# A language-model layer on one core: a front with three sequences in flight, row-group scores, and experts that start on half the tokens

## What was changed

All bodies are unrolled; the gather takes its indices directly and is waited for in three groups of 6, 4 and 2 blocks. `sum_rows(n + 1)` stands in body n; `transpose_x2` and `router` of sequence n-2 stand there too. The host permutes the columns of Wv and the rows of Wo so that even heads come first. Instead of spreading, k is copied twice, with the odd or the even heads zeroed by a per-partition scale, and four heads of one parity are scored from four 32-row groups into four banks. `square` takes two banks at once. Units go (0,0), (1,0), (0,1), (1,1), then as before, and the hidden and output products of the first unit are placed between the last sequences' steps; the search begins in unit 2 instead of 1. VectorE instead of GpSimd makes the low weights of experts 0 and 1, and GpSimd's `pow` makes the last two second norms.

```diff
+ROW_GROUPS = ((0, 0, NG), (1, 0, 4), (1, 4, NG))
+UNIT_ORDER = ((0, 0), (1, 0), (0, 1), (1, 1)) + tuple((e, c) for e in range(2, EXPERTS) for c in range(PARTS))
+LATE = BATCH - 2
...
-        FIRST_SEARCH = 1
+        FIRST_SEARCH = 2
...
-            def gather(n, par):
-                nc.gpsimd.tensor_copy(
-                    index_b[:, par, :].rearrange("p (a k) -> p a k", a=HALVES),
-                    index[:, bass.ds(n * HALVES, HALVES), :]).then_inc(s["index_copied"], 1)
-                pool.wait_ge(s["index_copied"], n)
...
+            for n in range(1, BATCH):
+                if n >= 2:
+                    pool.wait_ge(s["sums_mm"], n - 1)
+                for row_group, (a, low, high) in enumerate(ROW_GROUPS):
+                    for k in range(low, high):
+                        nc.gpsimd.indirect_dma_start(
+                            rows[:, n % 2, a * NG + k, :], None, table,
+                            bass.IndirectOffsetOnAxis(ap=index[:, n * HALVES + a, k:k + 1], axis=0))\
+                            .then_inc(rows_landed[n % 2][row_group], 16)
...
+            for n in range(LATE, BATCH):
+                pool.wait_ge(s["stats2_ready"], n + 1)
+                nc.gpsimd.tensor_tensor(rstd[:, 1, :], vareps[:, 1, :], neg_half[:], ALU.pow)\
+                    .then_inc(s["std2_ready"], 1)
...
+            def square(n, i):
+                if n:
+                    act.wait_ge(s["o_mm"], 2 * (n - 1) + i // 2 + 1)
+                act.wait_ge(s["s_mm"], 2 * n + i // 2 + 1)
+                nc.scalar.activation(probs[:, i, :, :], psum[:, 4 + 2 * (i % 2):6 + 2 * (i % 2), 0:3 * P],
+                                     ACT.Square, bias=1.0, scale=0.25).then_inc(s["sq_ready"], 1)
...
+            def qk_copies(n):
                 act.wait_ge(s["qk_mm"], n + 1)
...
-                nc.scalar.activation(qk_hi[:], ps_qk, ACT.Copy).then_inc(s["qk_hi_ready"], 1)
...
+                nc.scalar.activation(qk[:, n % 2, 0, :], ps_qk[:, 0, :], ACT.Copy).then_inc(s["qk_ready"], 1)
+                for odd in range(2):
+                    nc.scalar.activation(qk[:, n % 2, 1 + odd, :], ps_qk[:, 1, :], ACT.Identity,
+                                         scale=head_mask[:, odd:odd + 1]).then_inc(s["qk_ready"], 1)
...
+            def sum_rows(n):
+                if n:
+                    pe.wait_ge(s["qk_ready"], 3 * n)
+                for group, (a, first, end) in enumerate(ROW_GROUPS):
+                    pe.wait_ge(rows_landed[n % 2][group], 16 * (end - first) * (n // 2 + 1))
+                    for k in range(first, end):
+                        ins = mm(ps_sums[:, half(a)], rows[:, n % 2, a * NG + k, :], gate_diag[:, a, k, :],
+                                 start=k == 0, stop=k == NG - 1)
+                ins.then_inc(s["sums_mm"], 1)
...
+            def scores(n, odd):
+
+                pe.wait_ge(s["qk_ready"], 3 * n + 2 + odd)
+                if 4 * n + 2 * odd:
+                    pe.wait_ge(s["sq_ready"], 4 * n + 2 * odd)
+                for second in range(2):
+                    for j in range(4):
+                        row = slice(32 * j, 32 * j + 32)
+                        q, k = qk[row, n % 2, 0, :], qk[row, n % 2, 1 + odd, :]
+                        bank = psum[:, 4 + j, :]
+                        if second:
+                            ins = mm(bank[:, P:2 * P], k[:, half(1)], q[:, half(1)], start=True, stop=True)
+                        else:
+                            mm(bank.rearrange("p (x q) -> p x q", q=P)[:, 0:3:2, :], k[:, half(0)], q,
+                               start=True, stop=True)
+                ins.then_inc(s["s_mm"], 1)
...
+            def body(n):
                 scores(n, 0)
+                if n + 1 < BATCH:
+                    sum_rows(n + 1)
+                if n >= 2:
+                    transpose_x2(n - 2)
+                if n + 1 == BATCH:
+                    hidden(0, 0)
+                if n:
                     transpose_o(n - 1)
+                if n + 1 < BATCH:
                     encode(n + 1)
                 scores(n, 1)
+                if n >= 2:
+                    router(n - 2)
+                if n:
                     transpose_y(n - 1)
+                attend(n, 0)
+                if n:
+                    output_project(n - 1)
+                if n + 1 < BATCH:
                     transpose_x(n + 1)
                     project(n + 1)
+                else:
+                    hidden(0, 1)
+                attend(n, 1)
...
             def tail_only():
 
+                transpose_x2(BATCH - 2)
                 transpose_o(BATCH - 1)
-                hidden(0, 1)
+                hidden(0, 2)
+                router(BATCH - 2)
                 transpose_y(BATCH - 1)
+                output(0, 0)
                 output_project(BATCH - 1)
-                hidden(0, 2)
+                hidden(0, 3)
+                output(0, 1)
                 transpose_x2(BATCH - 1)
-                hidden(0, 3)
+                hidden(1, 0)
+                output(0, 2)
                 router(BATCH - 1)
```

More of the change, by code:

```diff
@@ L206, in lm_layer @@
         ps_xt = psum[:, 0, 0:SEQ]
[L207 to L216, removed]
-        def ps_log(n):
[L220 to L234, removed]
+        ps_qk = halves(psum[:, 0, :])
+        ps_sums = psum[:, 0, 0:SEQ]
+        ps_h = halves(psum[:, 1, SEQ:2 * SEQ])
+        ps_v = halves(psum[:, 1, 0:SEQ])
+        ps_y = halves(psum[:, 2, 0:SEQ])
+        ps_x2 = psum[:, 2, 0:SEQ]
+        ps_o = psum[:, 3, :]
+        ps_u = psum[:, 3, :].rearrange("p (x c) -> p x c", c=2 * FEAT)
+        ps_yt = psum[:, 3, 0:SEQ]
+        ps_table = psum[0:BYTES, 7, 0:D]
+        def ps_log(n):
+            return psum[0:EXPERTS, 3 if n == BATCH - 1 else 2, 0:SEQ]
         ps_hid = [psum[:, 2 * pair:2 * pair + 2, :].rearrange("p b t -> p (b t)") for pair in (0, 3)]
@@ L275, in lm_layer @@
             "acc_ready", "low_ready", "last_half", "last_part", "fin_mm", "fin_ready", "stored")
-        sums_mm = [sem(f"sums_mm{a}") for a in range(HALVES)]
-        sums_ready = [sem(f"sums_ready{a}") for a in range(HALVES)]
-        rows_landed = [[sem(f"rows_landed{p}{a}") for a in range(HALVES)] for p in range(2)]
+        rows_landed = [[sem(f"rows_landed{p}{g}") for g in range(len(ROW_GROUPS))] for p in range(2)]
         w_landed = [sem(f"w_landed{p}") for p in range(2)]
@@ L300, in next, with steps @@
                 return self.n
-        LOOPED = (BATCH - 3) // 2
-        def steps(eng, front_only, body, tail_only):
+        def steps(front_only, body, tail_only):
             front_only()
[L309 to L314, removed]
+            for n in range(BATCH):
+                body(n)
             tail_only()
@@ L410, in _ @@
                                     base=P - NGRAMS[0], pattern=[[-1, NG]], channel_multiplier=-1)
+            nc.gpsimd.affine_select(out=blocks[:], in_=blocks[:], compare_op=ALU.is_ge, fill=0.0,
+                                    base=0, pattern=[[-FEAT, HEADS]], channel_multiplier=1)\
+                .then_inc(link.sem, 1)
+            pool.wait_ge(link.sem, link.next())
+            nc.gpsimd.affine_select(out=blocks[:], in_=blocks[:], compare_op=ALU.is_ge, fill=0.0,
+                                    base=FEAT - 1, pattern=[[FEAT, HEADS]], channel_multiplier=-1)
             nc.gpsimd.iota(marks[:, STEPS, :], pattern=[[1, CANDS + 1]], base=0, channel_multiplier=0)
@@ L413, in _ @@
                            allow_small_or_imprecise_dtypes=True).then_inc(s["masks"], 1)
-            def gather(n, par):
-                nc.gpsimd.tensor_copy(
-                    index_b[:, par, :].rearrange("p (a k) -> p a k", a=HALVES),
-                    index[:, bass.ds(n * HALVES, HALVES), :]).then_inc(s["index_copied"], 1)
-                pool.wait_ge(s["index_copied"], n)
[L420 to L427, removed]
             for group, ((first, end), _) in enumerate(HASH_GROUPS):
                 pool.wait_ge(s["index_ready"], group + 1)
-                for a in range(HALVES):
-                    for k in range(first, end):
+                for row_group, (a, low, high) in enumerate(ROW_GROUPS):
+                    for k in range(max(first, low), min(end, high)):
                         nc.gpsimd.indirect_dma_start(
@@ L436, in _ @@
                             bass.IndirectOffsetOnAxis(ap=index[:, a, k:k + 1], axis=0))\
[L437 to L443, removed]
+                            .then_inc(rows_landed[0][row_group], 16)
+            for n in range(1, BATCH):
+                if n >= 2:
+                    pool.wait_ge(s["sums_mm"], n - 1)
+                for row_group, (a, low, high) in enumerate(ROW_GROUPS):
+                    for k in range(low, high):
[3 more added lines that the diff above has]
+                            .then_inc(rows_landed[n % 2][row_group], 16)
             def low_weights(e):
@@ L551, in high_weights @@
                 if e >= 2:
```

(185 more changed lines are left out.)

298 lines of the change are left out of this document (121 added, 177 removed).

## What the kernel has to compute

```python
# tokens: byte embedding, and six rows of hashed n-gram tables per token
acc[:, :s-n+1] += ngram_emb[i][hash_n(x) % 25000] / n * sigmoid(gates[i])      # n = 3..8
h = concat([byte_emb[x], acc / 6]) @ W_enc.T + b_enc
# attention: phi(x) = [1, x/2, x*x/(4*sqrt 2), off-diagonal products/4], causal
q, k, v = (layernorm(h) @ W.T for W in (Wq, Wk, Wv))                           # 8 heads of 16
y = phi(q) . cumsum(phi(k) v) / (phi(q) . cumsum(phi(k)) + 1e-12)
h = h + y @ Wo.T
# experts: softmax over the tokens, top 1024 tokens for each expert
x2 = layernorm(h).reshape(2048, 128)
vals, idx = top_k(softmax(x2 @ Wr, axis=0).T, 1024)
out_e = gelu(x2[idx] @ W1[e] + b1[e]) @ W2[e] + b2[e]
h = h + scatter_add(vals * out_e)
```

## The kernel as it stood

| what | before |
|---|---|
| time, median of 3 runs | 375.57 us (375.09 to 375.63) |
| profiled execution: time / span | 374.34 us / 372.6 us |
| TensorE busy | 316.3 us (85%) |
| VectorE busy | 250.0 us (67%) |
| ScalarE busy | 235.4 us (63%) |
| GpSimd busy | 125.9 us (34%) |
| chain that ended last | PE 40%, POOL 21%, issue 15%, DVE 15%, ACT 7%, DMA 1% |

### One profiled run, no edit

How to read it: one execution, slowest core, us unless ns; L and a number is a source line. 1 busy time by engine, 2 the same in 40 slices (tenths; PEclk the granted TensorE clock), 3 DMA queues, 4 the chain that set the end, 5 groups by cost and what they waited for, 6 DMA issues and landing times.

```text
span 372.6 us, 5498 instructions
## 1 busy us (share of the span) xinstructions
PE 316.3 (85%) x1805; PEld 247.3 (66%) x1805; DVE 250.0 (67%) x654; ACT 235.4 (63%) x346; POOL 125.9 (34%) x152
## 2 busy tenths in 40 slices
PE   1076688997997959776799999999999999999994
PEld 0065576685776746554467777777877877777874
DVE  6913245573857695774268897886456699898893
ACT  1211435563654726559388988979988787877750
POOL 5777777777777791000000310402002030120000
PEclk9996989998999978999889999999999999999999
DMA  5511212121111221000000010100751333300003
GB/s 123 167 49 50 52 49 52 49 52 49 49 49 43 53 82 59 1 2 0 0 0 2 1 58 1 56 1 2 269 246 56 113 113 114 113 0 2 0 1 114
DMA packets 13690, 21.34 MB, mean 57 GB/s; under 512 B 2849, under 2 KB 10018, under 8 KB 12578
## 3 DMA queue, kind: packets, MB, share of 16 engines
q1 hardware_dynamic: 10594, 14.74, 11.9%
q0 software_dynamic: 3072, 6.30, 6.5%
HBM read 19.92 MB, written 1.11 MB: 56 GB/s over the span
## 4 chain that ended last, share of the span: by engine, by line
PE 40%; POOL 21%; issue 15%; DVE 15%; ACT 7%; DMA 1%; POOLq 0%; DVEq 0%; ACTq 0%
POOL arena L424 17%; PE psum L1190 11%; PE psum L1192 10%; PE psum L1191 10%; DVE hid_lo L878 4%; POOL arena L434 3%; ACT hid L609 3%; DVE hits L917 2%; ACT hid_hi L617 2%; DVE arena L798 1%; DVE acc L976 1%; PE psum L1115 1%; PE psum L1147 1%; DVE part L966 1%; PE psum L1069 1%
## 5 line engine op out<-in xcount | busy, mean ns | idle before, releaser
L878 DVE TENSOR_TENSOR hid_lo<-hid,hid_hi 128x1024 fp32r<-128x1024 f32 x64 | 81.2, 1272 | 30.5 <-ACT hid_hi L617 30.1
L424 POOL DMA_INDIRECT arena<-in_table,index_b x84 | 81.6, 971 | 29.1 <-issue 23.5
L609 ACT ACTIVATE hid<-psum,b 128x1024 f32<-128x1024 f32 x64 | 71.2, 1114 | 24.0 <-PE psum L1192 23.7
L617 ACT ACTIVATE hid_hi<-hid 128x1024 fp32r<-128x1024 f32 x64 | 67.7, 1059 | 1.7
L449 POOL TENSOR_TENSOR w_lo<-w_in,w_hi 128x512 fp32r<-128x512 f32 x8 | 12.4, 1550 | 165.9 <-ACT w_hi L555 165.8
L1190 PE MATMUL psum<-hid_hi,w_hi 128*128 128x512 f32 x128 | 52.1, 407 | 3.0 <-DVE hid_lo L878 1.8
L1190 PE MATMUL psum<-x_hi,w_hi 128*128 128x512 f32 x128 | 51.4, 402 | 3.1 <-ACT hid L609 3.1
L1069 PE MATMUL psum<-arena 128*128 128x128 f32 x192 | 30.8, 321 | 23.5 <-DMA arena<-in_table,index_b 12.9
L1192 PE MATMUL psum<-x_lo,w_hi 128*128 128x512 f32 x128 | 50.6, 395 | 0.0
L1191 PE MATMUL psum<-x_hi,w_lo 128*128 128x512 f32 x128 | 50.5, 395 | 0.0
L1192 PE MATMUL psum<-hid_lo,w_hi 128*128 128x512 f32 x128 | 50.2, 392 | 0.0
(11 more groups left out here) (171 smaller groups left out, 513.4 us busy)
## 6 DMA issues: line engine op xcount, KB each, us to landing
w_bc<-weights_scratch SPq DMA_DIRECT2D x8, 1024.0 KB, 4.8
w_in<-in_w SPq DMA_DIRECT2D x16, 256.0 KB, 3.1
arena<-in_table,index_b POOLq DMA_INDIRECT x84, 2.6
out<-w_bc SPq DMA_DIRECT2D x4, 256.0 KB, 2.3
w_bc<-in_x_flat SPq DMA_DIRECT2D x1, 512.0 KB, 5.7
arena<-in_table,index POOLq DMA_INDIRECT x12, 3.0
win_i<-in_windows SPq DMA_DIRECT2D x1, 64.0 KB, 1.8
encb<-in_enc_byte_t SPq DMA_DIRECT2D x1, 64.0 KB
```

The costliest lines, as they stand in the source:

```text
L424: nc.gpsimd.indirect_dma_start(rows[:, par, c, :], None, table, bass.IndirectOffsetOnAxis(ap=index_b[:, par, c:c + 1], axis=0))\
L609: nc.scalar.activation(hid[:, g % HID_SLOTS, :], ps_hid[g % 2], ACT.Gelu, bias=b1[:, u // PARTS, f:f + 1]).then_inc(s["hid_ready"], 1)
L617: nc.scalar.activation(hid_hi[:, f, :], hid[:, g % HID_SLOTS, :], ACT.Copy)\
L878: V.tensor_tensor(hid_lo[:, f, :], hid[:, g % HID_SLOTS, :], hid_hi[:, f, :].bitcast(F32), ALU.subtract).then_inc(s["low_ready"], 1)
```

## Measured

Change in run time: -3.4%.

| what | before | changed |
|---|---|---|
| time, median | 375.33 us (373.61 to 375.63, 4 runs) | 361.65 us (361.11 to 363.68, 4 runs) |
| ratio | | 0.9655, 95% interval 0.9605 to 0.9704 |
| span of the profiled execution | 372.6 us | 359.4 us |

The kernel is 3.5% faster by the ratio, which is that of the means; the medians lie 13.7 us apart, where 27 us were forecast.

What follows compares the result with a forecast made beforehand. GpSimd's indirect DMAs were taken to bound the kernel up to the last gather, TensorE from about 190 us. Gathers 6, drain 12 and expert start 9 made 27 us off 375.6: 348 us, range 337 to 364.

Steps and rivals of the forecast that it cites:

- the gathers: Gather phase: without the index copy, 15.0 us a sequence instead of 16.0; last rows at about 129 us, 6 us less.
- the drain after the last rows: From last rows' landing to last attention: one body of roughly 12 us falls away, 12 us less.
- the start of the experts: Last attention to full TensorE, 22 us before: shrinks as experts start on the first four sequences, 9 us less.
- The full stage keeps its length: Expert stage once TensorE is full, from about 190 us before: its length unchanged, no term added or taken off.
- The way of ending slower: Bodies' longer in-order chain takes over 20 us instead of fitting in 15: about 381 us; chance of slower 0.05.
- The search one unit later: Search in the expert units, starting a unit later: nothing taken off for it.

## Afterwards

### Why the forecast gain was twice the measured one: one term missing, two too large

**What made the outcome.** The expert stage is 256 groups of three matmuls in either kernel, counted from 0, and the lead is how much earlier the changed kernel starts the same group. The front hands over to the full expert stage (group 24) 20.6 us earlier, and 6.8 us of that are given back in one place, where expert 2's weights are late in the new order of the expert units. 20.6 less 7.4 (6.8 at this handover, 0.6 in the rest of the stage) is the 13.2 us between the profiled spans of 372.6 and 359.4 us. The forecast of 27 us less had 6 for the gathers, 12 for the drain after the last rows and 9 for the start of the experts; it lies 13.8 us above the 13.2: 7.4 in the expert stage, 3.3 in the gathers and 3.1 in the drain. With only the unit order put back the kernel took 356.0 us (ratio to before 0.953, interval 0.944 to 0.962), and with expert 2's weights in a buffer of their own, filled a unit earlier, 356.7 us (0.951, 0.944 to 0.959), against 361.7 us (0.966, 0.961 to 0.970) for the change. (The leads are from one execution of each kernel; the executions of the kernel before took from 371.9 to 376.9 us, so a microsecond or two of a difference between kernels can be chance.)

**"The full stage keeps its length": this is the step that failed, as a missing term of 6.8 us.** The forecast took nothing off or on after TensorE was full. The new order was in the diff, and so was the place of expert 2's weight copies: buffers alternate between two experts, so expert 2 can only be filled once expert 0 is finished. In the old order ScalarE copies its weights in the third unit for use in the fifth, in the new order late in the fourth. ScalarE's copies and 4.55 us of GpSimd subtraction don't fit into what is left of it. TensorE waited 4.2 us, and the granted clock fell to half during the wait (0.50 from 206.0 to 212.2 us), matmuls starting 0.43 us apart instead of 0.23 for about 5 us, which with the restart is the other 2.6 us. The order is not all of it: the buffers were free at 197.8 us and ScalarE began the copies at 201.9, behind four operations that its program puts first. Both kernels without the stall also copy a unit earlier, so whether earlier copies in the new order would have been enough stays open. The lead over the kernel before was 20.3 us at the 56th group of products, 13.5 us at the 64th and 13.2 us at the last. With the spare buffer it stayed between 17.6 and 18.0 us over the same stretch.

**Gathers, 6 us forecast, 2.7 us measured.** The forecast had the last rows landing at 134.9 us before, and the sums that waited for them started at 135.1; in the changed kernel it was 132.4 us, not 129. The step from one gather to the next was read rightly, 1.25 us, but single gathers of up to 1.3 us break it: the first gathers of successive sequences start 16.0 us apart before and 15.3 after, not 15.0, which saves 4.4 us over six sequences. And the second sequence's gathers start 1.7 us later (24.0 us against 22.3), because VectorE's subtractions for experts 0 and 1 now stand beside a gather of the first sequence, which took 3.03 us instead of 0.95.

**The drain, 12 us forecast as one body fewer, 8.9 us measured, and not for one reason.** From the landing to the last attention matmul it was 32.1 us before and 23.2 after. 1.4 us of the 8.9 lie in the sums themselves, of which two blocks instead of six wait for the last rows. From the last sum to the last attention matmul it was 30.2 us before and 22.7 after. Moving the low weights from GpSimd to VectorE in the kernel before brought it to 28.0, unrolling and the direct gather to 26.3. The other 3.6 us belong to the reordered bodies with row-group scores in place of the spreading; these two were not tried apart. So a body less was worth less than the 11.9 us between the last two attentions of the kernel before; that bodies overlap is the likely reason, but no run shows it.

**The start of the experts, 9 us forecast, 9.0 us measured, for the wrong reason.** The forecast gave it to experts starting on the first four sequences. With the unit order put back, TensorE reached its 24th group of products at 176.7 us, against 177.0 with the new order: the order brings nothing, and that the number fits is luck. (From last attention it is 22.9 us with the old order and 21.4 with the new, but the drain before it is 1.5 us shorter with the old.) Instead, in the kernel before ScalarE waited 4.9 us for the transposed keys with two gelus of the first unit behind it in its program, and the granted clock was 0.50 for 3 us after the wait. The same kernel with the loops unrolled and the search moved one unit later spent 25.3 us from last attention to the 24th group instead of 30.4: 5.1 of the 9.0 us. The rest was only seen by difference. What may make it is the new arrangement of the last sequences' steps, and the two second norms that GpSimd now makes: between last attention and group 24 ScalarE changes its tables four times before and not once in the changed kernel, 1.28 us each.

**The whole, by kernels that add one part at a time** (spans of the profiled executions): before 372.6 us; low weights of experts 0 and 1 on VectorE 370.7; unrolled, gather without index copy 366.4; search a unit later 361.9; new bodies, row-group scores and GpSimd norms, still in the old unit order, 352.7; new unit order 359.4. The largest single step is the fourth, 9.2 us; its parts were not separated. By the medians of all executions the kernels take 375.5, 372.9, 367.7, 364.9, 356.0 and 361.7 us, so the search a unit later is worth 2.8 us by medians and 4.5 by spans, and the intervals of this kernel and the one before it overlap.

**The way of ending slower** (a body too long for the gather's pace) did not occur: the last gathers of the changed kernel follow each other at 1.25 us like the first, so they never waited for sums. The search one unit later cost nothing that the lead shows: 13.5 us at group 64, 13.3 at 128.

### What to carry to other kernels

When units of work that share double-buffered operands are reordered, compute for each buffer the distance from its last use to the next owner's first use, and lay the whole refill chain (here 1.1 us on ScalarE and 4.6 us on GpSimd) beside it, and look where the refill stands in the copying engine's program (here 4.1 us behind the buffers' release); a wait of 4.2 us on a full TensorE cost 6.8 us with the clock. An in-order engine that waits for a side task holds back everything behind it: place the side task where the main work ahead of it is already issued. And count progress of two kernels by the same unit of work over time: a lead that drops at one place names its cause at once.

### What the runs showed of the hardware

- **GpSimd and VectorE hold each other up.** Four GpSimd subtractions of two 128x512 operands from 133.5 to 138.4 us kept VectorE at two 128x128 operations for 5.4 us (0.6 to 0.7 us otherwise; the first alone took 5.14), and four VectorE subtractions of the same kind kept one indirect DMA issue at 3.03 us instead of 0.95. All six kernels in which VectorE makes these four have one such gather, of 2.4 to 3.0 us, and it ends 0.8 us after the last subtraction; the kernel before has none there:

```profile
16.64 0.67 DVE L733 TENSOR_TENSOR w_lo<-w_in,w_hi 128x512 fp32r<-128x512 f32 x1
16.90 3.03 POOL L390 DMA_INDIRECT arena<-in_table,index  x1 [0.30 <-issue]
17.23 0.67 DVE L734 TENSOR_TENSOR w_lo<-w_in,w_hi 128x512 fp32r<-128x512 f32 x1
17.83 0.68 DVE L733 TENSOR_TENSOR w_lo<-w_in,w_hi 128x512 fp32r<-128x512 f32 x1
18.43 0.67 DVE L734 TENSOR_TENSOR w_lo<-w_in,w_hi 128x512 fp32r<-128x512 f32 x1
```

  The Trainium skill, "SBUF — State Buffer", section "SBUF: two separate sides", says that VectorE and GpSimd share a pair of ports under an exclusive lock held for a whole instruction, which VectorE takes in a two-port mode or with two SBUF inputs against a GpSimd instruction that reads SBUF. It says that GpSimd cannot write the descriptors of its DMA while VectorE runs in a two-port mode. For VectorE behind GpSimd the trace agrees, with 5.14 us for one operation. For the gather the measurement goes further than the second sentence: plain subtractions with two SBUF inputs made it 3.03 us.
- **The same GpSimd subtraction took 1.27 us in the kernel before, after its last gather, and 2.3 us at 203 us** of the changed kernel, with VectorE busy beside it. The kernel before has both lengths in its expert stage too (2.35 us at 211 us, 1.29 at 258), so an estimate from the short case can be too small by nearly half.
- **The clock after a short wait.** In 4.2 us of idle TensorE the granted clock fell to its lower level (1.2 of 2.4 GHz, 0.50 from 206.0 to 212.2 us): matmul starts 0.43 us apart until about 212.5 us, then 0.23 again. The kernel before shows the same after 3.1 us of idle TensorE (0.50 from 187 to 190 us).
